# Chunked cross-attention on one core: V with alternating heads, q spread by DMA, P's low half on VectorE alone

**Profile.** How to read it: one execution, slowest core, us unless ns; L and a number is a source line. 1 busy time by engine, 2 the same in 40 slices (tenths; PEclk the granted TensorE clock), 3 DMA queues, 4 the chain that set the end, 5 groups by cost and what they waited for, 6 DMA issues and landing times.

```text
span 1360.0 us, 37482 instructions
## 1 busy us (share of the span) xinstructions
PE 1307.9 (96%) x14360; PEld 1110.3 (82%) x14360; DVE 1181.4 (87%) x1965; ACT 1090.9 (80%) x1674; POOL 988.2 (73%) x907
## 2 busy tenths in 40 slices
PE   5899999999999999999999999999999999999984
PEld 4788888888888888888888888888888888888873
DVE  5789889989998998988898888988988899988992
ACT  3677887978879787887978878897887988788772
POOL 3477777777777777777777777777777777777763
PEclk9999999999999999999999999999999999999997
DMA  3345554554645555554654645555554654655452
GB/s 100 101 120 116 133 168 113 152 153 126 183 110 170 139 133 144 147 159 110 167 139 123 181 114 165 135 139 143 148 156 113 184 126 119 177 125 164 109 149 78
DMA packets 245010, 188.09 MB, mean 138 GB/s; under 512 B 153696, under 2 KB 187488, under 8 KB 244832
## 3 DMA queue, kind: packets, MB, share of 16 engines
q1 hardware_dynamic: 244832, 185.69, 51.4%
HBM read 84.94 MB, written 33.55 MB: 87 GB/s over the span
## 4 chain that ended last, share of the span: by engine, by line
PE 71%; ACT 9%; POOL 5%; issue 4%; SPq 4%; DMA 4%; DVE 3%; ACTq 0%; POOLq 0%; DVEq 0%
PE qk_bank L697 21%; PE o_bank L788 11%; PE vy_bank L767 10%; PE vy_bank L697 9%; PE s_bank L722 9%; PE t_bank L736 6%; PE s_bank L713 3%; DMA mask<-in_mask_Bx1x_ff_dram 3%; SPq L344 2%; ACT q_sb L539 2%; POOL ctx_lo L443 1%; POOL z_sb L453 1%; SPq L370 1%; ACT ctx_hi L469 1%; ACT pt_hi L556 1%
## 5 line engine op out<-in xcount | busy, mean ns | idle before, releaser
L453 POOL TENSOR_TENSOR z_sb<-y_sb,x_sb 128x512 f32<-128x512 f32 x128 | 165.8, 1295 | 166.6 <-DVE y_sb L616 166.6
L411 POOL TENSOR_TENSOR probs<-probs,row_inv 128x512 f32<-128x512 f32 x256 | 269.1, 1051 | 4.2 <-DVE row_inv L638 4.1
L443 POOL TENSOR_TENSOR ctx_lo<-ctx_raw,ctx_hi 128x512 fp32r<-128x512 f32 x128 | 163.2, 1298 | 135.9 <-ACT ctx_hi L469 135.9
L788 PEld LDWEIGHTS o_bank<-pt_hi,v_sb 128*128 128x128 f16 x4096 | 217.2, 118 | 44.3 <-issue 33.2
L788 PE MATMUL o_bank<-pt_hi,v_sb 128*128 128x64 f16 x4096 | 244.7, 199 | 4.5 <-DVE pt_lo L631 3.3
L539 ACT ACTIVATE q_sb<-qk_bank,q_bias 64x512 f16<-64x512 f32 x256 | 175.0, 684 | 87.2 <-PE qk_bank L697 82.3
L602 DVE SCALAR_TENSOR_TENSOR q_sb<-qk_bank,q_bias,q_sb 64x512 f16<-64x512 f32 x256 | 192.0, 750 | 50.9 <-ACT q_sb L539 49.0
L518 ACT ACTIVATE probs<-probs 128x512 f32<-128x512 f32 x256 | 166.8, 652 | 83.6 <-DVE probs L625 82.3
L788 PE MATMUL o_bank<-pt_lo,v_sb 128*128 128x64 f16 x2048 | 230.4, 198 | 0.0
L722 PEld LDWEIGHTS s_bank<-k_sb,q_sb 128*128 128x128 f16 x3072 | 193.3, 98 | 30.2
L722 PE MATMUL s_bank<-k_sb,q_sb 128*128 128x128 f16 x3072 | 213.2, 219 | 0.0
(11 more groups left out here) (68 smaller groups left out, 2837.4 us busy)
## 6 DMA issues: line engine op xcount, KB each, us to landing
ctx_raw<-in_ctx_dram SPq DMA_DIRECT2D x64, 512.0 KB, 4.7
k_sb<-k_dense SPq DMA_DIRECT2D x512, 64.0 KB, 2.1
v_sb<-v_dense SPq DMA_DIRECT2D x512, 64.0 KB, 3.7
x_sb<-in_x_dram SPq DMA_DIRECT2D x64, 512.0 KB, 6.0
mask<-in_mask_Bx1x_ff_dram SPq DMA_DIRECT2D x64, 256.0 KB, 5.1
out_dram<-w_rows SPq DMA_DIRECT2D x64, 256.0 KB, 5.0
out_dram<-w_t SPq DMA_DIRECT2D x48, 256.0 KB, 2.9
out_dram<-out_sb SPq DMA_DIRECT2D x16, 256.0 KB, 4.2
```

What stands on the lines that cost most here:

```text
L411: pool.tensor_tensor(p3, p3, inv, ALU.mult).then_inc(normed, 1)
L443: pool.tensor_tensor(ctx_lo[v % 2][:, ci, :], ctx_raw[v % 2][:, ci, :], ctx_hi[v % 2][:, ci, :].bitcast(F32), ALU.subtract).then_inc(ctx_l ...
L453: pool.tensor_tensor(z_sb[:, v % UB, g, :], y_sb[y % 2][:, :], x_sb[v % 2][:, g, :], ALU.add) \
L788: ins = nc.tensor.matmul(dst, v_sb[v % 2][:, v_place(chunk), 64 * low:64 * low + P, 2 * g + part], pt[r % 2][:, pcol:pcol + CHUNK], start= ...
```

**Timings so far.**

| | before |
|---|---|
| median of 3 (us) | 1357.98 (1353.35 to 1359.64) |
| profiled execution, own time / span (us) | 1361.91 / 1360.0 |
| TensorE matmul busy / weight load busy (us) | 1307.9 / 1110.3 |
| VectorE / ScalarE / GpSimd busy (us) | 1181.4 / 1090.9 / 988.2 |
| DMA packets; share of 16 engines' span in q1 | 245010; 51.4% |
| chain of waits that ended last | TensorE 71%, ScalarE 9%, GpSimd 5% |

**Reference program.**

```python
def _chunk_attn(q, k, v, masks, W_in, b_in, W_out, b_out):   # q = k = v = context
    N, C, T = q.shape
    H, Dh = (NUM_HEADS, C // NUM_HEADS)                       # 8 heads of 32
    nc = T // CHUNK                                           # chunks of 64
    Wq, Wk, Wv = jnp.split(W_in, 3, axis=0)
    bq, bk, bv = jnp.split(b_in, 3, axis=0)
    def proj(t, W, b):
        t = t.transpose(0, 2, 1) @ W.T + b
        return t.reshape(N, nc, CHUNK, H, Dh)
    qh, kh, vh = proj(q, Wq, bq), proj(k, Wk, bk), proj(v, Wv, bv)
    scores = jnp.einsum('bnqhd,bnkhd->bnhqk', qh, kh) * scale
    km = masks[:, 0, :].reshape(N, nc, CHUNK)
    scores = scores + jnp.where(km[:, :, None, None, :] > 0, 0.0, NEG)
    attn = jax.nn.softmax(scores, axis=-1)
    out = jnp.einsum('bnhqk,bnkhd->bnqhd', attn, vh).reshape(N, T, C)
    out = out @ W_out.T + b_out
    return out.transpose(0, 2, 1) * masks

out = _chunk_attn(ctx, ctx, ctx, mask, W_in, b_in, W_out, b_out) + x
mu = jnp.mean(out, axis=2, keepdims=True)
var = jnp.mean(jnp.square(out - mu), axis=2, keepdims=True)
return (out - mu) * jax.lax.rsqrt(var + EPS)
```

**Change tried.** V's dense tile and its spread tile get a new order: the two columns that a weight read alternates between belong to the two halves of the 128 channels of a group, so that a weight is read with a stride of two elements instead of four, and the DMA moves runs of 128 bytes instead of 256 (twice as many). W_V's columns are permuted for that at the start. q is evicted with all 128 partitions into a dense tile, its bank being read in the order (x, x+256), and two DMAs for each half of the channels spread it in runs of 256 bytes; the scores read q as a weight with a stride of two. P's low half is made by VectorE in all steps; the copy by ScalarE and the subtraction by GpSimd are gone. The projections of q, k and V start one step earlier against the scores, output projection and what follows one step later. The y tile is single.

```diff
-FIRST = -12
+FIRST = -13
-LAST = STEPS + 15
+LAST = STEPS + 16
...
-        q_sb = [sb(f"q_sb{i}", [P, 2, G, CU, 2 * CHUNK], F16) for i in range(2)]
+        q_dense = [sb(f"q_dense{g}", [P, 2, UNIT // 2, 2], F16) for g in range(G)]
+        q_sb = [sb(f"q_sb{i}", [P, G, 2, CU // 2, 2 * CHUNK, 2], F16) for i in range(2)]
...
-        v_dense = [sb(f"v_dense{i}", [P, 2, P, G, 2], F16) for i in range(2)]
-        v_sb = [sb(f"v_sb{i}", [P, CU, 2 * P, 2 * G], F16) for i in range(2)]
+        v_dense = [sb(f"v_dense{i}", [P, 2, G, 2, P], F16) for i in range(2)]
+        v_sb = sb("v_sb", [P, P + 2 * CU * G * 2 * 2 * P], F16)
...
-            return at.item(-5 + lag, 1, SB, UNITS * 4)
+            return at.item(-6 + lag, 1, SB, UNITS * 4)
+
+        def q_bank():
+            return qk_bank[:, :].rearrange("p (c x) -> p x c", c=2)
...
-            return at.item(-2 + lag, 2, SB // 2, UNITS * 2)
+            return at.item(-3 + lag, 2, SB // 2, UNITS * 2)
...
-            return at.item(9 + lag, 2, SB // 2, UNITS * G)
+            return at.item(10 + lag, 2, SB // 2, UNITS * G)
...
-            return v_dense[half][:, :, :, :, part].rearrange("p a x g -> p a g x")
+            return v_dense[half][:, :, :, part, :]
...
+        def v_tiles(v):
+
+            return v_sb[:, P:].rearrange("p (i n y) -> p i n y", i=2, y=2 * P)[:, v % 2, :, :]
+
+        def v_pair(half, ab):
+            return 2 * ab + half
+
+        def v_lanes(v, chunk, g, part, low):
+
+            tile = ((v % 2 * CU + v_place(chunk)) * G + g) * 2 + part
+            first = P + 2 * P * tile - P * low
+            return v_sb[:, first:first + 2 * P].rearrange("p (m l) -> p m l", l=2)[:, :, low]
...
+                if spread_q is not None:
+                    v, g = spread_q
+                    for up in range(2):
+                        rows = slice(64 * up, 64 * up + 64)
+                        dst = q_sb[v % 2][rows, g, :, :, CHUNK * up:CHUNK * up + CHUNK, :]
+                        sp.dma_start(dst.rearrange("p s n t c -> p (s n) (t c)"),
+                                     q_dense[g][rows, :, :, :].rearrange("p s (n t) c -> p (s n) (t c)", t=CHUNK)) \
+                          .then_inc(q_spread[v % 2], 16)
...
                     for ab in range(2):
                         for slot in range(2):
+                            cols = slice(64 * slot, 64 * slot + 64)
                             src = v_dense[half][64 * ab:64 * ab + 64, :, :, :, :] \
-                                .rearrange("p a (l y) g s -> p (a l) (y g s)", l=2)[:, :, P * slot:P * slot + P]
-                            first = v_place(4 * half + ab)
-                            dst = v_sb[v % 2][64 * slot:64 * slot + 64, first:first + 2, :, :] \
-                                .rearrange("p c (l y) s -> p (c l) (y s)", l=2)[:, :, P * slot:P * slot + P]
+                                .rearrange("p a g s y -> p (a g s) y")[:, :, cols]
+                            dst = v_tiles(v)[64 * slot:64 * slot + 64, 8 * v_pair(half, ab):8 * v_pair(half, ab) + 8, cols]
                             sp.dma_start(dst, src).then_inc(v_spread[half], 16)
...
-                        for up in range(2):
-                            rows, cols = slice(64 * up, 64 * up + 64), slice(CHUNK * up, CHUNK * up + CHUNK)
-                            ins = nc.scalar.activation(
-                                q_sb[v % 2][rows, HI, g, :, cols],
-                                qk_bank[rows, :].rearrange("p (c t) -> p c t", t=CHUNK), ACT.Identity,
-                                bias=q_bias[rows, g:g + 1])
-                        ins.then_inc(qk_hi_done, 1)
+                        wait(act, at, q_spread[(v - 1) % 2], UB // 2, (v + 1) // 2, 16 * 2 * G)
+                        nc.scalar.activation(q_dense[g][:, HI, :, :], q_bank(), ACT.Identity,
+                                             bias=q_bias[:, g:g + 1]).then_inc(qk_hi_done, 1)
...
-                    if is_last(r):
-
-                        wait(act, at, pt_lo_last_done, UB, r // SU)
-                        nc.scalar.activation(pt_whole, t_bank[r % 2][:, :], ACT.Copy)
                     nc.scalar.activation(pt_hi[r % 2][:, :], t_bank[r % 2][:, :], ACT.Copy).then_inc(pt_hi_done, 1)
...
-                if r is not None and not is_last(r):
+                if r is not None:
 
                     wait(dve, at, pt_hi_done, SB, r + 1)
                     dve.tensor_tensor(pt_lo[r % 2][:, :], t_bank[r % 2][:, :], pt_hi[r % 2][:, :], ALU.subtract) \
...
-                                    dst, q_sb[v % 2][:, a, g, chunk, :],
+                                    dst, q_sb[v % 2][:, g, a, chunk % 4, :, chunk // 4],
...
-                                    ins = nc.tensor.matmul(dst, v_sb[v % 2][:, v_place(chunk), 64 * low:64 * low + P, 2 * g + part],
+                                    ins = nc.tensor.matmul(dst, v_lanes(v, chunk, g, part, low),
                                                            pt[r % 2][:, pcol:pcol + CHUNK],
```

More of the change, by code:

```diff
@@ L50 @@
 CU = UNIT // CHUNK
+V_HALF = (P + 2 * CU * G * 2 * 2 * P) // 2
 UNITS, STEPS = N * UB, N * SB
@@ L160, in build @@
         pt_hi = [sb(f"pt_hi{i}", [P, 4 * P], F16) for i in range(2)]
-        pt_whole = w_t[:, 0:4, :].rearrange("p a c -> p (a c)")
         pt_lo = [sb(f"pt_lo{i}", [P, 4 * P], F16) for i in range(2)]
@@ L165, in build @@
         o_whole = [sb(f"o_whole{i}", [P, G, UNIT // 2], F32) for i in range(2)]
-        y_sb = [sb(f"y_sb{i}", [P, UNIT], F32) for i in range(2)]
+        y_sb = sb("y_sb", [P, UNIT], F32)
         z_sb = sb("z_sb", [P, UB, G, UNIT], F32)
@@ L199, in build @@
         v_spread = [sem(f"v_spread{i}") for i in range(2)]
+        q_spread = [sem(f"q_spread{i}") for i in range(2)]
         stored = [sem(f"stored{i}") for i in range(UB * G)]
@@ L207, in build @@
         turned, pt_hi_done = sem("turned"), sem("pt_hi_done")
-        pt_lo_done, pt_lo_last_done = sem("pt_lo_done"), sem("pt_lo_last_done")
+        pt_lo_done = sem("pt_lo_done")
         attended, o_hi_done, o_lo_done = sem("attended"), sem("o_hi_done"), sem("o_lo_done")
@@ L220, in scores_of @@
             return at.item(lag, 1, SB, STEPS)
-        def is_last(r):
-            return r % SU == SU - 1
-        def wait_pt_lo(eng, at, r):
-            if is_last(r):
-                wait(eng, at, pt_lo_last_done, UB, r // SU + 1)
-            else:
-                wait(eng, at, pt_lo_done, UB * (SU - 1), r // SU * (SU - 1) + r % SU + 1)
         def qk_of(at, lag=0):
-            return at.item(-5 + lag, 1, SB, UNITS * 4)
+            return at.item(-6 + lag, 1, SB, UNITS * 4)
+        def q_bank():
+            return qk_bank[:, :].rearrange("p (c x) -> p x c", c=2)
         def v_of(at, lag=0):
-            return at.item(-2 + lag, 2, SB // 2, UNITS * 2)
+            return at.item(-3 + lag, 2, SB // 2, UNITS * 2)
         def o_of(at):
@@ L249, in ctx_load_of @@
         def ctx_load_of(at):
-            return at.item(-12, 4, UB, UNITS)
+            return at.item(-13, 4, UB, UNITS)
         def ctx_split_of(at, lag=0):
-            return at.item(-7 + lag, 4, UB, UNITS)
+            return at.item(-8 + lag, 4, UB, UNITS)
         def mask_load_of(at):
@@ L261, in x_load_of @@
         def x_load_of(at):
-            return at.item(5, 4, UB, UNITS)
+            return at.item(7, 4, UB, UNITS)
         def rstd_of(at):
-            return at.item(25, SB, 1, N)
+            return at.item(26, SB, 1, N)
         def out_of(at, lag=0):
             for v in range(UB):
-                n = at.item(26 + lag + v, SB, 1, N)
+                n = at.item(27 + lag + v, SB, 1, N)
                 if n is not None:
@@ L328, in step @@
                     waits += [(k_lo_done, UB * G, v * G + g + 1, 1), (scored, SB, (v - 1) * SU, 1)]
+                spread_q = None
+                if j is not None and j % 4 >= G:
+                    spread_q = v, g = j // 4, j % 2
+                    if v < 2 and g == 0:
+                        sp.wait_ge(q_zeroed, v + 1)
+                    waits += [(q_lo_done, UB * G, v * G + g + 1, 1), (scored, SB, (v - 1) * SU, 1)]
                 v_ctx, v_mask, v_x = ctx_load_of(at), mask_load_of(at), x_load_of(at)
@@ L358, in step @@
                     v, half = w // 2, w % 2
-                    if v < 2 and half == 0:
-                        sp.wait_ge(v_zeroed, v + 1)
+                    if w == 0:
+                        sp.wait_ge(v_zeroed, 2)
                     wait(sp, at, v_lo_done, SB // 2, w + 1)
@@ L423, in step @@
                     pool.tensor_tensor(shift[:, :], shift[:, :], minus_one[:, :], ALU.mult).then_inc(rstd_done, 1)
[L424 to L429, removed]
                 h = o_of(at)
@@ L452, in step @@
                     wait(pool, at, out_done, UB * G, y - UB * G + 1)
-                    pool.tensor_tensor(z_sb[:, v % UB, g, :], y_sb[y % 2][:, :], x_sb[v % 2][:, g, :], ALU.add) \
```

(58 more changed lines are left out.)

**Outcome.** Slower: a run takes 0.66% more time than it did.

The changed kernel takes 1365.95 us (median of 20) against 1357.82 us, a ratio of 1.0066 (95% interval 1.0051 to 1.0082): slower by 0.66%.

What follows compares the result with a forecast made beforehand. The prediction took TensorE to bound the kernel. From 1358 us it took 37 for attention products, added 6 for fill and drain, and took 8 for q's eviction and stalls: about 1319, said as 1320 us, range 1300 to 1368.

Steps and rivals of the forecast that it cites:

- TensorE sets the pace and relief of the others is worth little: Steady stretch: TensorE busy 595.23 of 600 us, so less work on other engines gives back only a few microseconds of stalls.
- The bound of about 10 us for all stalls: Steady state of 1,200 us: removing work from engines other than TensorE can give back about 10 us of stalls.
- the attention product was bound by its strided weight load: Attention matmul: 34.6 ns per product against 28 by columns, from V's stride of four; stride of two saves about 37 us.
- one more step of lag costs 6 us and shorter evictions give 8 back: Fill and drain: one more step costs about 6 us; shorter q eviction in the fill and the stalls return some 8.
- the forecast of 1320 us: Whole kernel: likeliest time 1320 us, with chances faster 0.66, same 0.14, slower 0.20.
- V's term: Attention products with V read at a stride of two: about 6 ns x 24 x 256 steps = 37 us saved.
- the sum: Whole kernel's time: 1358 - 37 + 6 - 8, about 1319 us, said as 1320.
- The strongest way to slower: DMA engines: 262,144 more packets ask for 106% of the span, q and V late, about 1420 us; slower 0.20.

**Why it became slower, and where the prediction failed.**

The main cause: q's spread by DMA adds 256 issues to SyncE's queue, which issues one after the other at about 0.64 us each. q's data stands ready and is issued up to ten microseconds late, behind the DMAs of k, mask and V and, once per sequence, the output stores; the first scores of a unit wait for it, 44.0 us in 27 waits, and after a wait of 3.05 us TensorE ran at half its clock for some 6 us. With the same DMAs issued from ScalarE's queue instead the kernel took 1320.92 us, with q evicted as before and no DMA for it 1317.79 us, against 1365.95 us as changed. With q's spread cut into twice as many DMAs of the same bytes it took 1475.85 us, in a single execution.

**That TensorE sets the pace and relief of the others is worth little** was right for q's evictions: with the two half-tile passes put back, at 461.19 us of ScalarE in a stretch of 600 us where the change has 394.40, TensorE was busy for all of the 600 us. The bound of about 10 us for all stalls did not hold: it was read from the kernel before, and with shorter attention products TensorE waited longer for the others (next two points).

**That the attention product was bound by its strided weight load** was right. With a stride of two elements instead of four the load fell from 118 to 98 ns and 24 products from 0.83 to 0.72 us. The term was put at 37 us; 0.11 us x 256 steps is 28 us. What was mis-sized is how much of the excess goes: 34.6 ns fell to 30 ns, not to 28. With the V part alone the kernel went from 1357.02 to 1338.28 us, 19 of the 28 us; there TensorE's waits for q's eviction on VectorE had risen from 12.0 to 14.9 us and those for the mask from 5.5 to 13.9 us, which is about what is missing. The Trainium skill, in "SBUF — State Buffer", section "Door 1: The DMA port swizzle", says that a 16-byte line of SBUF gives full bandwidth from two accesses to it on, so that bf16 can be strided within such a line for free. Our stride of four fp16 elements, 8 bytes, is two accesses per line, and the trace disagrees for weight loads: 118 ns against 98 ns.

**That one more step of lag costs 6 us and shorter evictions give 8 back**, a net of -2 us, was too small; no run measured the two terms by themselves. The lags together with P's low half on VectorE, q evicted as before, took the kernel from 1338.28 us (V part alone) to 1317.79 us: TensorE's waits for the mask fell from 13.9 to 0.4 us and those for q's eviction from 14.9 to 7.7 us. The two parts need each other: with the lags, but the last low half of a unit on GpSimd, it took 1409.19 us. So it is partly luck that the kernel with q's DMAs on ScalarE's queue lands on the forecast of 1320 us: V's term was 9 us too large and this one some 18 us too small.

**The step that failed is what the sum left out**: q's spread was counted as two evictions saved, and its DMAs only as a risk to the DMA engines. The price of the issue was not in the sum, though the trace before had it, in SyncE's issues and in its waits:

```profile
703.67 2.58 SPq L344 DMA_DIRECT2D k_sb<-k_dense  x4
...
SPq L344 <- POOL k_dense L403: 353.1, 63, 7.5
```

A DMA took SyncE about 0.65 us to issue, and 256 more of them are some 160 us for one queue. The queue had waits left to pay this on average: those for k were 353.1 us before and 63.8 us after (251.3 us already with the V part alone, which adds no issue). But not where q was due: in 27 of the 64 units TensorE waited for q, longest once per sequence, where the eight stores stand too. With only the stores moved to ScalarE's queue the time was 1347.51 us and the wait 21.8 us, so half of the wait goes with them. Other issues keep the rest: in one wait of 2.03 us that stayed, q's second half had been issued 7.9 us after it was ready, behind k, q's first half, mask and V.

**The strongest way to slower had the right victim and the wrong cause.** q did arrive late, but not for want of DMA bandwidth, and TensorE never waited for V's spread. 262,144 added packets at the old mean of 45.7 ns were to ask for 106% of the span; the queue's share rose to 67.4%. The 266,240 packets that the page counts more took (67.4% x 1362.7 - 51.4% x 1360) x 16 = 3,500 us, about 13 ns each.

Nor did any term have the clock: from 680 to 700 us, a stretch with a wait of 3.05 us for q, the granted clock of the changed kernel is 0.83 on average, in the 20 us after it 1.00. How the loss divides can be estimated from two traces: against the kernel with q's DMAs on ScalarE's queue, TensorE waits 34 us longer for q (44.0 against 10.0) and is busy 12 us longer with the same products (1281.3 against 1269.0, at a mean granted clock of 0.987 against 0.996); the two medians are 45 us apart.

**What to carry to other kernels.**

A DMA had three prices here: its bytes, its latency (2.8 us from issue to landing for q), and the time of the queue that issues it. Before adding small DMAs to a queue, add up its issues per period (here about 0.64 us each), look at the period's fullest stretch and not at the mean, and see what stands ahead of the urgent one; on ScalarE's queue, which had time to spare, the same 256 DMAs left the kernel within 3 us of the one without them. The Trainium skill, in "DMA: Bandwidth & Descriptors", section "Issuing engines are not separate DMA queues", says that issuing from several engines saves only the issuing sequencer's time, which is usually small relative to the DMA itself. Here it was about 0.64 us of issue against 2.8 us to landing, and since it adds up in one queue, saving it was worth 45 us of 1366.

And when short products cost more than their columns, compare the weight loads of two groups of the same shape: 118 against 98 ns gave away the stride.

**What the runs showed that was not expected.**

A weight load with a stride of two 16-bit elements took 98 to 99 ns, as long as one without a stride; only the stride of four took 118 ns. V's evictions to SBUF with a stride of four elements took 1351 ns on ScalarE, and 601 ns when written without a gap; q's read of its bank in the order (x, x+256) took 690 ns for 128x512, no longer than k's plain read (682 to 690 ns). And SBUF-to-SBUF runs of 128 and 256 bytes were cheap: 266,240 more packets in q1 took about 13 ns of a DMA engine each, on average. With q's spread in a queue of its own, its 135,168 packets took 13.6% of 16 engines' span of 1320.6 us, about 21 ns each; the other 131,072 are V's, whose doubled runs carry no more bytes than before.
